# Fuller unused products, picking rows written by ScalarE, and another order of loads ahead of an attention

### Which function is being tuned?

```python
# block 0: values and keys are ctx_1024, queries are layernorm(x)
v = values.reshape(N, v_len, HEADS, HEAD_DIM)
k = keys.reshape(N, k_len, HEADS, HEAD_DIM)
q = query.reshape(N, q_len, HEADS, HEAD_DIM)
energy = jnp.einsum('nqhd,nkhd->nhqk', q, k)
attn = jax.nn.softmax(energy / jnp.sqrt(jnp.float32(EMBED_SIZE)), axis=3)
out = jnp.einsum('nhql,nlhd->nqhd', attn, v).reshape(N, q_len, EMBED_SIZE)
return out @ w_out.T + b_out
# block 1: the same form, with projections of queries, keys and values
...
x = x + _L0_xattn_ref(ctx_1024, ctx_1024, _layernorm(x, axis=-1), L0_xattn_w_out, L0_xattn_b_out)
```

### Which lines change?

The picking rows are no longer loaded by eight DMAs; ScalarE writes them with eight copies from 16 columns that come with the constants. The loads of keys and queries of the first batch in attention 0 are given to the queue in another order: the first group's keys ahead of the query stores, the second group's keys behind them, then queries of two groups, then the remaining keys and queries. The unused products of the first two steps of attentions 0 and 1 take 128 rows, not 84, of other data (the key parts in attention 0, a constant in attention 1, which so waits for that constant). Ahead of attention 0 there are two more `keep_busy` products.

```diff
-CONST = dict(..., eidx=E, bo0=P)
+CONST = dict(..., eidx=E, selrow=H, bo0=P)
...
-            def load_keys(phase, b):
+            def load_keys(phase, b, q0=0, q1=4):
                 sp.wait_ge(S[f"k_stored{b}"], 16 * NPART * (phase + 1))
-                for q in range(4):
+                for q in range(q0, q1):
...
-            def load_queries(phase, b):
+            def load_queries(phase, b, q0=0, q1=4):
                 sp.wait_ge(S[f"q_stored{b}"], 16 * (NPART + 2) * (phase + 1))
-                for q in range(4):
+                for q in range(q0, q1):
...
             sp.dma_start(ctxT[:, SK:NK], d["ctxT"][:, SK:NK]).then_inc(s.ld_ctxT1, 16)
-            for b in range(B):
-                for q in range(4):
-                    sp.dma_start(Kst[0:MAXR, b, 4 * q:4 * q + 4, :], d["sel"]).then_inc(s.ld_sel, 16)
             store_keys(0, 0)
-            load_keys(0, 0)
+            load_keys(0, 0, 0, 1)
             store_queries(0, 0)
-            load_queries(0, 0)
+            load_keys(0, 0, 1, 2)
+            load_queries(0, 0, 0, 2)
+            load_keys(0, 0, 2, 4)
+            load_queries(0, 0, 2, 4)
             sp.dma_start(onesel[:, :, :], d["onesel"]).then_inc(s.ld_onesel, 16)
...
             act.wait_ge(s.setup_dve, 1)
             warm(ACT.Exp)
+            act.wait_ge(s.ld_const, 16)
+            for b in range(B):
+                for q in range(4):
+                    act.copy(Kst[0:MAXR, b, 4 * q:4 * q + 4, :],
+                             C["selrow"][0:MAXR, 4 * q:4 * q + 4].unsqueeze(2).to_broadcast([MAXR, 4, SK]))\
+                        .then_inc(s.sel_ready, 1)
             act.wait_ge(s.setup_pool, 3)
             attention(0)
...
                     pe.wait_ge(S[f"q_loaded{b}{h0 // 4}"], 16 * NPART * (a + 1))
+                    if a == 0:
+                        pe.wait_ge(s.sel_ready, 4 * b + h0 // 4 + 1)
...
                         if a < 2 and step < 2:
                             for _ in range(3):
-                                pe.matmul(bank(6), identb[0:ROWS_A, :], Kst[0:ROWS_A, 0, 0, :], start=True, stop=True)
+                                pe.matmul(bank(6), identb[:, :], Kparts[:, 0, 0:SK] if a == 0 else onesel[:, :, :],
+                                          start=True, stop=True)
...
-            keep_busy(6, 6)
+            keep_busy(8, 6)
             pe.wait_ge(s.q_split, NPART)
-            pe.wait_ge(s.ld_sel, 16 * 4 * B)
             pe.wait_ge(s.rows_zero, 1)
             pe.wait_ge(s.masks_ready, 1)
             attention(0)
...
             pe.wait_ge(s.ld_zero, 16 * 4 * B)
+            pe.wait_ge(s.ld_onesel, 16)
             pe.wait_ge(s.v1_read, B)
             attention(1)
```

More of the change, by code:

```diff
@@ L64 @@
 NEG = -1e30
-CONST = dict(ident=P, mask_n=P, mask_t=P, cos=NT * HD, sin=NT * HD, tokpos=2, eidx=E, bo0=P)
+CONST = dict(ident=P, mask_n=P, mask_t=P, cos=NT * HD, sin=NT * HD, tokpos=2, eidx=E, selrow=H, bo0=P)
 COLS = dict(ln0_w=E, ln0_b=E, fc1_b=E * 4, gcol=5, bq3=8, bk3=8, rms1=1, rms2=1, bq1=1, bk1=1, maskk=KT,
@@ L213, in bankb @@
             return ps[:, b, :].bitcast(BF16)
-        names = """ld_const ld_x ld_ctxT ld_ctxT1 ld_ctx ld_cols ld_rows ld_sel ld_onesel ld_zero rows_zero ld_wa ld_wb ld_fc1 ld_fc2
+        names = """ld_const ld_x ld_ctxT ld_ctxT1 ld_ctx ld_cols ld_rows sel_ready ld_onesel ld_zero rows_zero ld_wa ld_wb ld_fc1 ld_fc2
             ld_w12 ld_w3s ld_b12 ld_w2 ld_wd ld_w3 ld_idx ld_w13 ld_w2e
@@ L1925 @@
         tokpos=np.stack([i, i + P], 1).astype(f32), eidx=row(np.arange(E, dtype=f32)),
-        bo0=row(a["L0_xattn_b_out"])))
-    sel = np.zeros((4 * NPART, 4, SK), bfloat16)
+        selrow=(i[:, None] % 4 == np.arange(H)[None, :] % 4).astype(f32), bo0=row(a["L0_xattn_b_out"])))
     onesel = np.zeros((P, 4, P), bfloat16)
     for c in range(4):
-        sel[c::4, c] = 1
         onesel[PAD + c:MROW:4, c] = 1
@@ L1958 @@
     arrays = {
-        "zeros": np.zeros((4 * NPART, 4, SQ), bfloat16), "const": const, "cols": cols, "rows": rows, "sel": sel, "onesel": onesel,
+        "zeros": np.zeros((4 * NPART, 4, SQ), bfloat16), "const": const, "cols": cols, "rows": rows, "onesel": onesel,
         "x": a["x"].reshape(NT, P, P).transpose(1, 0, 2),
```

### Where does the old version spend its time?

The page is one execution under the profiler, slowest core; times in us unless marked ns, Lnnn a source line. Parts: engine busy times, 40 slices in busy tenths (PEclk is TensorE's granted clock), DMA queues, the critical chain, the costliest instruction groups (busy, mean ns, idle before and its releaser), DMA issues.

```text
span 627.6 us, 8841 instructions
## 1 busy us (share of the span) xinstructions
PE 543.7 (87%) x3217; PEld 296.8 (47%) x3218; DVE 367.4 (59%) x948; ACT 286.8 (46%) x487; POOL 84.2 (13%) x81
## 2 busy tenths in 40 slices
PE   6499997899988999978789549899999966887997
PEld 2133443477762344444456113455555745544565
DVE  6475853444457678339624565977876377542544
ACT  0015783433310367815636516877777014552521
POOL 4000000000000000002436069400000141000000
PEclk9655999799997589999799877999999978998999
DMA  6579001005113300000000000000000500000000
GB/s 151 171 192 418 26 2 30 2 17 150 36 37 96 123 1 2 2 1 0 1 0 1 2 0 0 1 1 2 0 1 3 200 0 1 2 2 1 0 1 17
DMA packets 11658, 26.53 MB, mean 42 GB/s; under 512 B 2208, under 2 KB 6688, under 8 KB 10976
## 3 DMA queue, kind: packets, MB, share of 16 engines
q1 hardware_dynamic: 11616, 25.98, 13.1%
HBM read 22.82 MB, written 3.15 MB: 41 GB/s over the span
## 4 chain that ended last, share of the span: by engine, by line
PE 65%; DVE 18%; issue 7%; ACT 5%; POOL 3%; DMA 2%; SPq 1%; DVEq 0%; ACTq 0%; POOLq 0%
PE ps L1347 6%; PE ps L1617 5%; PE ps L1526 5%; PE ps L1510 5%; PE ps L1499 5%; PE ps L1626 5%; PE ps L1868 4%; PE ps L1379 4%; PE ps L1445 4%; PE ps L1471 3%; DVE mxs L826 2%; PE ps L1877 2%; DVE xn L777 2%; POOL rstd L464 1%; PE ps L1579 1%
## 5 line engine op out<-in xcount | busy, mean ns | idle before, releaser
L826 DVE TENSOR_REDUCE mxs<-ps 128x1 f32<-128x512 f32 x128 | 82.1, 683 | 36.3 <-PE ps L1347 35.9
L547 ACT ACTIVATE PR<-ps 128x1024 f32<-128x1024 f32 x80 | 76.7, 973 | 35.0 <-PE ps L1379 18.8
L1347 PE MATMUL ps<-Kst,Qst 84*128 84x512 bf16 x128 | 54.2, 503 | 12.9 <-DMA Qst<-q_rows 11.4
L556 ACT COPY Qst<-ps 12x1024 bf16<-12x1024 bf16 x24 | 24.0, 1000 | 77.8 <-PE ps L1418 77.8
L463 POOL TENSOR_SCALAR ve<-mv 128x4 f32<-128x4 f32 x11 | 2.6, 235 | 414.6 <-DVE mv L765 357.6
L908 DVE TENSOR_REDUCE nm<-ps 128x1 f32<-128x512 f32 x64 | 41.1, 684 | 23.6 <-PE ps L1499 23.6
L1579 PE MATMUL ps<-ctxT,const_t 128*128 128x512 f32 x86 | 42.8, 645 | 6.1 <-DMA const_t<-in_const 6.1
L596 ACT ACTIVATE Qst<-ps,nm 128x512 f32<-128x512 f32 x64 | 45.3, 708 | 2.9 <-DVE nm L908 2.8
L1379 PE MATMUL ps<-Qst,Kst 84*128 84x256 bf16 x256 | 45.8, 310 | 0.3
L588 ACT COPY PR<-ps 128x512 f32<-128x512 f32 x64 | 37.8, 594 | 17.2 <-PE ps L1510 17.2
L354 DVE SCALAR_TENSOR_TENSOR x<-ps,comb,x 128x128 f32<-128x128 f32 x64 | 18.0, 345 | 39.4 <-PE ps L1626 32.5
(11 more groups left out here) (327 smaller groups left out, 902.9 us busy)
## 6 DMA issues: line engine op xcount, KB each, us to landing
Kst<-k_rows SPq DMA_DIRECT2D x48, 96.0 KB
FC<-in_fc SPq DMA_DIRECT2D x2, 2048.0 KB, 12.0
Qst<-q_rows SPq DMA_DIRECT2D x48, 48.0 KB
FC<-in_w SPq DMA_DIRECT2D x1, 2048.0 KB, 8.1
k_rows<-REP SPq DMA_DIRECT2D x12, 128.0 KB, 3.1
REP<-in_w SPq DMA_DIRECT2D x1, 1536.0 KB, 6.8
q_rows<-REP SPq DMA_DIRECT2D x20, 64.0 KB, 2.1
FC<-in_w2e SPq DMA_DIRECT2D x1, 1024.0 KB, 10.2
```

Of the source, the lines that this page charges most:

```text
L547: act.activation(PRg[:, g % 2, u * 1024:u * 1024 + width], bank(3 + 2 * (n % 2), 2)[:, 0:width], ACT.Exp, scale=scale).then_inc(s.p_ready, 1)
L826: i = dve.tensor_reduce(m[:, u // 4, u % 4:u % 4 + 1], bank(n % 2), AX_X, ALU.max)
L1347: i = pe.matmul(bank(n % 2), Qst[0:ROWS_A, b, h, q0:q0 + P], Kst[0:ROWS_A, b, h, :], start=True, stop=True)
```

### How fast was the old version?

| | before |
|---|---|
| time, median of 3 runs | 631.07 us (630.42 to 632.12) |
| time of the profiled execution | 629.55 us |
| its span | 627.6 us |
| TensorE busy | 543.7 us (87%) |
| VectorE busy | 367.4 us (59%) |
| ScalarE busy | 286.8 us (46%) |
| mean granted TensorE clock | 0.908 |

### Did it help?

Run time went down by 3.1%.

The changed kernel takes 611.37 us (median of 4 runs, 608.38 to 611.74); the kernel before, over all its runs beside it, 630.75 us. The ratio is 0.9689, with a 95% interval of 0.9649 to 0.9728. The profiled execution took 611.74 us, against 629.55 us.

The account below looks back on a forecast made before the run. The prediction took a chain of transfers, then TensorE at half clock, to bound the kernel where the change acts. An earlier start (4.5 us) plus a higher clock (12 us) summed to 16.5 us, giving 614.5 us, range 607 to 623 us.

Parts of the forecast that it names:

- an earlier start: Start of attention 0: its first score product, at 24.53 us before, comes 4.5 us earlier, all on the path.
- a higher clock: First steps of attentions 0 and 1: full clock instead of about half saves 5 to 7.5 us each, 12 us taken together.
- the nine key loads moved behind the query stores: Queue ahead of attention 0: only three of twelve key loads stay ahead, so query stores start about 3.6 us earlier.
- the picking rows' leaving the queue: Queue ahead of attention 0: the key split mostly hides their 3.24 us, but their traffic no longer delays key stores; 1 us added.
- ScalarE's copies of the picking rows cost nothing: ScalarE before the first maxima: it has nothing to do until then, so its eight copies should be free.
- The forecast for the first two steps: Attentions 0 and 1: at full clock a first step lasts some 6.1 us, not 8.5, saving 2.4 us for each of two.
- the two steps behind them: Third and fourth steps of attentions 0 and 1: up to 2.5 us saved if the clock lasts through them.
- the rows in use keep the clock: TensorE in the first steps: inference under the 12 us clock term, that 128-row products hold full clock as in steady steps.

### Why was the prediction right, and which of its steps was not?

The kernel went from 630.75 to 611.37 us; 614.5 us was forecast, with a range of 607 to 623. Both terms of the forecast, an earlier start and a higher clock, are there. That their sum came so near is partly luck: the start gave 1.45 us more than forecast, the clock 2.25 us less, and 2.0 us came from parts that the change doesn't touch.

**Main cause.** TensorE ran the first 30 to 37 us of two attentions at 1.2 GHz, and the 128-row unused products bring it back to 2.4 GHz within the first step. That gives 6.3 us in attention 0 and 3.5 us in attention 1; the earlier start of attention 0 gives another 5.95 us. With only the 128-row products added to the kernel before, the time was 618.80 us, and attention 0 came down from 77.75 to 71.12 us although it started as late as before. With the unused products of the changed kernel cut back to 84 rows, attention 1 went back to 74.88 us, its first 30 us at half clock; attention 0, ahead of which TensorE had waited only 0.62 us in that execution, kept the full clock through its first two steps. So the 128 rows did it, and not the order of the loads.

Nor was it the new data. The first 84 rows of the constant that attention 1 multiplies are all zeros, so cutting the rows there also took the ones away. But 84 rows of real keys stayed at half clock as well, in both attentions of the kernel before. And 128 rows brought the clock back about 3 us after the fall in both attentions of the changed kernel, with the key parts in one, and in the other with a constant that has three ones and 125 zeros in each column.

**The earlier start was forecast as 4.5 us and was 5.95 us.** The forecast took 3.6 us from the nine key loads moved behind the query stores and 1 us from the picking rows. With the old order put back, and the picking rows still by ScalarE, the start moved from 18.58 to 21.92 us: the order is worth 3.3 us, close to the 3.6 us forecast. The other 2.6 us come from the picking rows' leaving the queue, and this term, forecast as 1 us, was mis-sized. Their issue was indeed hidden: the key stores behind them were issued by 8.03 us, and without them by 8.01 us. But their transfers held the key stores up, which landed, to let the key loads go, at 12.40 us with them and at 9.74 us without; the median store took 4.7 us to land with them and 2.2 us without. That ScalarE's copies of the picking rows cost nothing held: they ended by 20.2 us, and ScalarE's first copy of maxima came at 29.9 us.

**The clock was forecast to give 12 us and gave 9.8 us.** The forecast for the first two steps, 2.4 us each, was right: in attention 0 they took 6.5 and 6.0 us, not 8.5 and 9.0. The forecast also allowed up to 2.5 us for the two steps behind them, if the clock lasted. It lasted through the third step, which gave another 1.3 us in attention 0. Then the clock fell again at 40 and 204 us, after a third step with 84-row products only and with TensorE idle for over a fifth of the time. In attention 1 this took back 2.3 us: the first three steps became 5.8 us shorter, but the fourth and fifth 2.3 us longer, because the kernel before had its full clock back by then. With 128-row products in the third step as well, that fall was gone in both attentions and the time was 604.39 us; those products also filled idle time of TensorE, so it stays open whether the rows or the idle time let the clock fall there.

**The inference "the rows in use keep the clock" was wrong as it was put.** Where TensorE didn't wait, 84-row products kept 2.4 GHz for 12 us and more: with the waits ahead of both attentions filled, the kernel took 612.09 us with 84 rows and 613.11 us with 128, no difference that the intervals show. What let the clock fall ahead of the attentions is the idle wait (2.83 us ahead of attention 1 in the changed kernel, 8.5 us ahead of attention 0 before). The rows matter after the fall: at 1.2 GHz, with 84-row products, TensorE was busy 14.00 of 14.00 us and was granted no more; with 128-row products in between, the clock rose.

The Trainium skill ("TensorE: Matmul & The Clock Gate", Part 1: The HAM clock gate) says that the gate follows how busy TensorE has been: idle time halves the clock, and sustained activity restores it. The falls behind the waits agree with it (8.5 and 2.8 us idle, then 0.50). By that rule as it stands the kernel before would have come back to full clock while TensorE was kept busy, and the new products would have given little; the 37 us at half clock with TensorE all but always busy show that "busy" in a profile isn't enough here.

What stays open: why the second fall comes at different places, 14 to 23 us after the start of an attention in the six profiled kernels that show it; whether a number of rows between 84 and 128 would bring the clock back; and how often each course of the clock occurs, since it was read from one execution of each kernel.

### What carries over to other kernels?

When a busy TensorE is the limit, look at its granted clock in that stretch before anything else: a stretch that is 100% busy at 0.50 has up to a factor of two in it, and the stage's true limit may be another engine. Products that nobody reads help only if they are of the kind that brings the clock back, here with all 128 rows; or else fill the wait that makes it fall, which was worth as much here (612.09 us with 84 rows and the waits filled, 611.37 us with 128 rows and the waits left). When several transfers stand ahead of one start, give the queue the first group's whole chain first, and move what an idle engine can write itself out of the queue.

### What did the runs show of the hardware that was not expected?

The clock depends on its own past. The same 84-row products in attention 1 ran at 1.00 for 12 us when they followed 128-row work without a gap, and at 0.50 for some 30 us when they followed a wait of 2.84 us. And eight small loads of 12 rows each held up the stores issued behind them: from the last store's issue to the first load that needs them it took 4.4 us with the small loads ahead and 1.7 us without, although the stores were issued at the same time.
